# Fewer and regrouped idle matmuls, reordered loads, semaphores for drains, four gate buffers and a new order of pieces in a four-block network on eight cores

**Profile.** The page is one execution under the profiler, slowest core; times in us unless marked ns, Lnnn a source line. Parts: engine busy times, 40 slices in busy tenths (PEclk is TensorE's granted clock), DMA queues, the critical chain, the costliest instruction groups (busy, mean ns, idle before and its releaser), DMA issues. The chain is left out here.

```text
span 242.9 us, 6530 instructions; the slowest of 8 cores (238.2 to 242.9 us)
## 1 busy us (share of the span) xinstructions
PE 226.7 (93%) x2483; PEld 174.4 (72%) x2483; DVE 181.4 (75%) x538; ACT 148.1 (61%) x256; POOL 135.8 (56%) x148
## 2 busy tenths in 40 slices
PE   6688999999999889999999999998889999899994
PEld 2255976888586658789898897663765677789993
DVE  1488876787678888887777787987548975887775
ACT  3366437999777856374755643668511699756561
POOL 2143652597669668479656541534601099964851
PEclk9999999999999999999999999997958999999998
DMA  6997897000000004000000000000000000000000
GB/s 129 262 352 232 204 318 250 0 4 0 4 0 0 3 0 177 0 3 1 3 1 3 0 3 3 0 4 0 3 3 0 3 0 4 3 4 0 24 0 24
DMA packets 7038, 12.28 MB, mean 51 GB/s; under 512 B 2272, under 2 KB 5088, under 8 KB 6496
## 3 DMA queue, kind: packets, MB, share of 16 engines
q1 hardware_dynamic: 6144, 10.48, 13.9%
q10 hardware_dynamic: 864, 1.40, 2.4%
HBM read 11.61 MB, written 0.26 MB: 49 GB/s over the span
## 5 line engine op out<-in xcount | busy, mean ns | idle before, releaser
L697 POOL TENSOR_TENSOR work_mem<-work_mem 128x512 f16<-128x512 f32 (+1 forms) x59 | 66.8, 1143 | 44.5 <-ACT work_mem L856 44.5
L847 ACT ACTIVATE work_mem<-set 128x512 f32<-128x512 f32 (+1 forms) x60 | 34.5, 577 | 27.3 <-PE set L1448 24.8
L856 ACT ACTIVATE work_mem<-work_mem 128x512 f16<-128x512 f32 (+1 forms) x60 | 36.4, 614 | 15.3 <-DVE work_mem L1127 10.9
L1127 DVE TENSOR_TENSOR work_mem<-work_mem,set 128x512 f32<-128x512 f32 (+1 forms) x53 | 35.4, 669 | 9.8 <-ACT work_mem L847 4.6
L762 POOL TENSOR_TENSOR seq_mem<-work_mem,seq_mem 128x1024 f16<-128x1024 f32 x9 | 19.1, 2135 | 13.6 <-ACT seq_mem L937 13.1
L1504 PE MATMUL bO<-w2F1hi,work_mem 128*128 128x128 f16 x248 | 24.0, 219 | 0.1
L665 POOL TENSOR_TENSOR rstd<-vpe,neghalf 128x2 f32<-128x2 f32 x12 | 8.5, 707 | 22.5 <-DVE vpe L1015 22.4
L1146 DVE TENSOR_TENSOR work_mem<-work_mem,set 128x512 f32<-128x512 f32 (+1 forms) x24 | 15.4, 641 | 4.7 <-PE set L1483 3.5
L1188 DVE SCALAR_TENSOR_TENSOR x<-bO,rgate,x 128x128 f32<-128x128 f32 x56 | 16.9, 344 | 2.4 <-PE bO L1504 2.1
L1504 PEld LDWEIGHTS bO<-w2F1hi,work_mem 128*128 128x128 f16 x248 | 17.1, 98 | 1.1 <-DVE x L1188 0.3
L824 ACT ACTIVATE xn<-x,shift,rstd 128x128 f32<-128x128 f32 x24 | 10.5, 485 | 11.3 <-DVE shift L1029 11.3
(11 more groups left out here) (276 smaller groups left out, 596.4 us busy)
## 6 DMA issues: line engine op xcount, KB each, us to landing
conv_mem<-convw_dram SPq DMA_DIRECT2D x1, 2304.0 KB, 14.9
stage_mem<-w1g_dram SPq DMA_DIRECT2D x1, 1152.0 KB, 7.6
stage_mem<-w1u_dram SPq DMA_DIRECT2D x1, 1152.0 KB, 12.3
stage_mem<-w_dram SPq DMA_DIRECT2D x1, 1152.0 KB, 14.6
conv_mem<-spreadm_dram SPq DMA_DIRECT2D x1, 512.0 KB, 4.2
stage_mem<-w1g_dram SPq DMA_DIRECT2D x1, 448.0 KB, 11.3
stage_mem<-w_dram ACTq DMA_DIRECT2D x1, 448.0 KB, 11.9
stage_mem<-w1u_dram SPq DMA_DIRECT2D x1, 448.0 KB, 12.4
```

Source lines behind the costliest of these rows:

```text
L697: pool.tensor_tensor(ehh[1][:, g % HHDEEP, 0:w], eh[:, g % HDEEP, 0:w], ehh[0][:, g % HHDEEP, 0:w], ALU.subtract)\
L847: act.activation(eact[:, g % 2, 0:st.width], gate_of(g)[:, 0:st.width], func, scale=scale).then_inc(S["e_act_ready"], 1)
L856: act.activation(ehh[0][:, g % HHDEEP, 0:w], eh[:, g % HDEEP, 0:w], ACT.Copy).then_inc(S["e_hhi_ready"], 1)
L1127: return dve.tensor_tensor(dst, act_of(g), up, ALU.mult)
```

**Starting point.**

- time, median of 3 runs: 243.56 us (243.51 to 243.7)
- the profiled execution, slowest core's span: 242.9 us (cores: 238.2 to 242.9)
- TensorE (PE) busy: 226.7 us, 93%
- VectorE (DVE) busy: 181.4 us, 75%
- ScalarE (ACT) busy: 148.1 us, 61%
- GpSimd (POOL) busy: 135.8 us, 56%
- share of the chain of waits: PE, DVE, VectorE's queue (DVEq): 9%, 3%, 0%
- `sel` load: 352.0 KB, 8.0 us from issue to landing
- `ident` load: 64.0 KB, 8.1 us from issue to landing
- first chunk of `w1g`: 256.0 KB, 3.8 us from issue to landing

**Reference program.**

```python
def layernorm(x): return (x - mean(x)) / sqrt(var(x) + 1e-5)
def experts(x, Wr, W1, W3, W2):            # F0; F1 has a shared expert beside it
    w, idx = top2(softmax(x @ Wr.T))
    h = silu(x @ W1[e]) * (x @ W3[e])      # for every expert e
    return sum(gate[e] * (h @ W2[e]) for e in all_experts)
def attention(x, wq, wk, wv, wo):          # 16 heads of 8, rotary, slope per head
    s = rope(x @ wq.T) @ rope(x @ wk.T).T + slope * (k_pos - q_pos)
    return softmax(causal(s)) @ (x @ wv.T) @ wo.T
def mixer(u):                              # projection, causal conv with 4 taps, PReLU,
    ...                                    # chunked state-space sum, gate, norm, W_in3
for f in (F0, M, F0, F1, A, F1):           # x: (16, 256, 128) float32
    x = x + f(layernorm(x))
```

**Modification.**

- Loads: `ident` and `wr0` move from SyncE's queue to ScalarE's, behind the first chunk of `w1g`; `w1u`'s first chunk moves from ScalarE's queue to SyncE's, behind both halves of `x`; `w2`'s first chunk goes to ScalarE's queue.
- The table `sel`, which widens 16 gates to 1408 rows, is no longer loaded (128 x 1408 bf16). A 128 x 16 table is loaded instead, and GpSimd copies it 88-fold into `sel`.
- Drains of VectorE and GpSimd are replaced by waits of the engine on a semaphore that its own instructions count up.
- Idle matmuls after the start: 23 + 20 + 28 become 14 groups of 2. All now multiply a tile of zeros; before, the middle and late ones multiplied the identity and a mask. The 16 at the start stay.
- The activation's output has four buffers instead of two, in memory of its own.
- All planned times in `AT` are new, and so is the order of instructions on every engine.

```diff
-HDEEP, HHDEEP = 3, 4
+ADEEP, HDEEP, HHDEEP = 4, 3, 4
...
+IDLE = [
+        (0, 2), (0, 2), (0, 2), (0, 2), (0, 2), (12, 2), (12, 2), (12, 2), (42, 2), (42, 2), (42, 2), (42, 2), (42, 2), (42, 2)]
+
+AT = {
...
+    "whi": [5.89, 7.24, 9.34, 10.84, 15.01, 16.57],
+    "wlo": [6.54, 7.89, 14.13, 15.82, 20.03, 22.02],
...
+    "T": [5.05, 16.45, 38.45, 60.38, 67.79, 88.72, 98.84, 118.30, 132.46, 160.47, 181.30, 209.19],
...
+    "A": [11.30, 13.66, 16.46, 18.82, 20.42, 23.84, 28.64, 35.16, 40.01, 42.42, 46.55, 50.90, 74.08, 77.29, 78.81, 80.35, 83.92, 88.39, 91.51,
+        94.54, 96.04, 98.15, 100.63, 102.89, 103.56, 106.87, 109.24, 111.28, 113.31, 115.34, 117.37, 119.59, 121.63, 123.03, 126.05, 128.75,
+        130.78, 132.45, 137.83, 142.59, 146.99, 148.99, 184.21, 188.02, 190.35, 192.86, 195.80, 199.91, 203.11, 205.77, 207.80, 210.94, 212.24,
...
+    "down": [28.65, 30.23, 30.24, 32.51, 33.23, 33.90, 38.30, 54.76, 55.43, 56.10, 56.77, 57.44, 86.08, 89.72, 90.77, 91.50, 93.47, 94.15, 99.70,
+        102.16, 105.42, 106.15, 107.53, 108.85, 109.91, 111.94, 113.97, 116.01, 118.04, 119.60, 121.64, 124.71, 126.06, 128.76, 133.07, 136.46,
+        137.85, 140.13, 142.60, 150.20, 153.24, 156.88, 193.52, 197.33, 201.44, 204.43, 205.78, 207.81, 209.95, 213.56, 217.10, 218.47, 221.82,
+        223.80, 223.91, 226.55, 226.56, 227.09, 228.85, 229.54],
...
+    "project": [134.06, 163.19],
...
+    "idle": [9.13, 9.57, 10.00, 10.43, 11.29, 67.35, 67.78, 72.37, 166.99, 168.04, 175.15, 178.15, 178.59, 178.92],
+}
...
-        sel = sb("sel", [P, TILES["F0"] * P], BF16)
+        sel, selp = sb("sel", [P, TILES["F0"] * P], BF16), sb("selp", [P, E0], BF16)
...
-        eact, eh = work_mem.take([P, 2, 512]), work_mem.take([P, HDEEP, 512])
+        eact, eh = sb("eact", [P, ADEEP, 512]), work_mem.take([P, HDEEP, 512])
...
-        ROUTER, LATE_ROUTER = [("experts", experts), ("identb", identb)], [("wr1", wr["F1"]), ("rb", rb)]
+        ROUTER, LATE_ROUTER = [("selp", selp), ("experts", experts), ("identb", identb)], [("wr1", wr["F1"]), ("rb", rb)]
...
-            "A": [10.15, 11.69, 17.99, 20.77, 22.62, 25.48, 27.02, 38.62, 40.68, 42.22, 47.92, 53.16, 75.59, 80.32, 82.11, 87.16, 88.7,
-                90.25, 92.71, 97.1, 98.95, 101.74, 103.52, 105.72, 107.26, 110.01, 112.32, 114.3, 116.28, 118.51, 120.64, 122.62, 124.6,
-                126.58, 128.56, 130.1, 131.64, 133.62, 135.6, 139.14, 141.56, 148.94, 183.05, 186.95, 190.27, 192.91, 195.65, 200.46,
...
-            "down": [23.5, 24.16, 26.02, 28.44, 31.1, 31.76, 48.58, 56.88, 57.54, 58.2, 58.86, 59.55, 91.67, 93.37, 94.03, 94.69, 95.35,
-                96.11, 104.4, 106.27, 107.92, 109.35, 111.33, 111.99, 113.64, 115.62, 117.6, 119.83, 121.96, 123.94, 125.92, 127.9, 130.76,
-                132.96, 134.94, 137.17, 139.8, 142.22, 146.48, 151.84, 155.27, 156.94, 190.93, 199.8, 203.08, 205.95, 207.5, 209.48,
-                211.16, 213.99, 217.29, 219.93, 221.91, 223.23, 223.89, 227.19, 227.85, 229.17, 229.83, 231.11],
...
-            "project": [137.83, 167.56],
...
-        IDLE_MID = [(59.553, 12), (62.643, 4), (67.433, 3), (71.758, 1)]
-        IDLE_EARLY = [(8.603, 4), (10.148, 3), (12.348, 6), (14.483, 10)]
-        IDLE_LATE = [(152.998, 2), (157.608, 2), (159.538, 3), (161.638, 3), (164.618, 5), (175.353, 4), (177.698, 3), (179.448, 4),
-                     (181.908, 2)]
...
             sp.dma_start(x[:, 0:ST, :], x_dram[:, 0]).then_inc(x_loaded[0], 16)
-            load(sp, "wr0", wr["F0"], wr0_loaded)
-            load(sp, "ident", ident, ident_loaded)
             sp.dma_start(x[:, ST:2 * ST, :], x_dram[:, 1]).then_inc(x_loaded[1], 16)
+            load_first(sp, "w1u", 0)
             load_first(sp, "w1g", 1)
             load_first(sp, "w1u", 1)
-            load_first(sp, "w2", 0)
             load(sp, "convw", convw, conv_loaded)
...
-            def chain(ins):
-
-                ins.then_inc(pool_step, 1)
-                pool.drain()
+            class Chain:
+
+                done = 0
+
+                def link(self, ins):
+                    ins.then_inc(pool_step, 1)
+                    self.done += 1
+                    pool.wait_ge(pool_step, self.done)
+
+            ch = Chain()
 
...
+            def gates_widened():
+                yield AT["sel"][0]
+                pool.wait_ge(router_loaded, ALL_ROUTER)
+                pool.tensor_copy(sel[:, :].rearrange("p (e i) -> p e i", i=I0), selp[:, :].unsqueeze(2).broadcast_to([P, E0, I0])).then_inc(sel_ready, 1)
...
             load_first(act, "w1g", 0)
-            load_first(act, "w1u", 0)
-            load(act, "sel0", sel, sel_loaded)
+            load(act, "ident", ident, ident_loaded)
+            load(act, "wr0", wr["F0"], wr0_loaded)
             for n, dst in ROUTER:
                 load(act, n, dst, router_loaded)
+            load_first(act, "w2", 0)
             load_first(act, "w2", 1)
...
-                    if g >= 2:
-                        act.wait_ge(S["e_h_ready"], g - 1)
+                    if g >= ADEEP:
+                        act.wait_ge(S["e_h_ready"], g - ADEEP + 1)
                     func, scale = (ACT.Tanh, 0.5 / WSCALE) if g in BY_TANH else (ACT.Silu, 1.0 / WSCALE)
-                    act.activation(eact[:, g % 2, 0:st.width], gate_of(g)[:, 0:st.width], func, scale=scale).then_inc(S["e_act_ready"], 1)
+                    act.activation(eact[:, g % ADEEP, 0:st.width], gate_of(g)[:, 0:st.width], func, scale=scale).then_inc(S["e_act_ready"], 1)
...
+
                 def add(self, ins):
                     ins.then_inc(dve_step, 1)
+                    self.done += 1
 
                 def join(self):
-                    dve.drain()
+                    dve.wait_ge(dve_step, self.done)
...
                         dve.tensor_scalar(lg, ps, 1.0 / WSCALE, None, ALU.mult).then_inc(misc_sem(use), 1)
-                        dve.drain()
+                        misc_wait(dve, use, 1)
...
-            def zero_products(n):
+            def zero_products(bank, n):
 
                 for _ in range(n):
-                    nc.tensor.matmul(idle_bank[:, :], gT[:, 0:P], gT[:, :], start=True, stop=True)
-
-            zero_products(FILL_START)
+                    nc.tensor.matmul(bank, zeros[:, 0:P], zeros[:, :], start=True, stop=True)
+
+            zero_products(idle_bank, FILL_START)
             pe.wait_ge(ident_loaded, 16)
 
-            def idle_early():
-                for at, n in IDLE_EARLY:
-                    yield at
-                    zero_products(n)
-
-            def idle_mid():
-
-                for at, n in IDLE_MID:
-                    yield at
-                    pe.wait_ge(attn_loaded, ALL_ATTN)
-                    wait_gate_bank(pe, NSEQ * PER_STAGE["F0"])
-                    for _ in range(n):
-                        nc.tensor.matmul(gate_bank, identb[:, :], maskq[:, :], start=True, stop=True)
-
-            def idle_late():
-
-                for at, n in IDLE_LATE:
-                    yield at
-                    wait_gate_bank(pe, NSEQ * (PER_STAGE["F0"] * 2 + PER_STAGE["F1"]))
-                    for _ in range(n):
-                        nc.tensor.matmul(gate_bank, identb[:, :], maskq[:, :], start=True, stop=True)
+            def idle():
+
+                for i, (g, n) in enumerate(IDLE):
+                    yield AT["idle"][i]
+                    if g:
+                        wait_gate_bank(pe, g)
+                    zero_products(gate_of(g), n)
 
```

More of the change, by code:

```diff
@@ L84 @@
 F1_FIRST = next(g for g, st in enumerate(STEPS) if st.kind == "F1")
+IDLE = [
+        (0, 2), (0, 2), (0, 2), (0, 2), (0, 2), (12, 2), (12, 2), (12, 2), (42, 2), (42, 2), (42, 2), (42, 2), (42, 2), (42, 2)]
+AT = {
+    "sel": [7.58],
+    "whi": [5.89, 7.24, 9.34, 10.84, 15.01, 16.57],
+    "wlo": [6.54, 7.89, 14.13, 15.82, 20.03, 22.02],
+    "rhi": [5.79],
+    "rlo": [6.03],
+    "mixhi": [31.92],
+    "mixlo": [36.38],
+    "tap": [20.43, 24.62, 26.45, 35.95],
+    "taphi": [26.22, 26.76, 31.53, 38.50],
+    "taplo": [32.45, 37.62, 38.71, 38.72],
+    "rate": [23.08],
+    "latehi": [32.90, 34.37, 48.64, 55.99, 57.45, 58.92, 62.47, 63.93, 82.68],
+    "latelo": [38.32, 53.67, 60.35, 61.95, 66.48, 79.71, 81.31, 82.91, 99.72],
+    "weights_hi": [30.20],
+    "weights_lo": [42.09],
+    "stats": [0.70, 10.08, 34.89, 58.67, 64.14, 84.62, 95.38, 110.16, 129.75, 158.59, 175.58, 206.51],
+    "rstd": [0.24, 11.11, 35.92, 59.70, 65.83, 85.66, 96.41, 113.58, 130.79, 159.62, 176.61, 207.55],
+    "shift": [6.12, 13.89, 37.38, 60.43, 67.07, 87.58, 97.78, 114.32, 131.64, 160.58, 178.81, 208.66],
+    "xn": [6.48, 15.53, 37.74, 60.79, 67.43, 87.94, 98.42, 114.72, 132.13, 161.14, 180.95, 209.02],
+    "T": [5.05, 16.45, 38.45, 60.38, 67.79, 88.72, 98.84, 118.30, 132.46, 160.47, 181.30, 209.19],
+    "xhi": [7.89, 17.41, 39.62, 62.19, 69.68, 89.37, 99.89, 120.94, 133.53, 162.82, 182.58, 210.41],
```

(150 more changed lines are left out.)

99 lines of the change are left out of this document (removed), and 43 rows, old and new, of the table AT.

**Outcome.** Slower: a run takes 4.2% more time than it did.

The changed kernel takes 253.66 us (median of 4 runs, 253.02 to 254.15) for 243.55 us of the kernel before: a ratio of 1.0418, 95% interval 1.0394 to 1.0443. It is 10.1 us slower. The profiled execution took 253.02 us, with cores of 245.8 to 251.2 us. Every core is longer than the longest one before (242.9 us), so the loss is not that of one unlucky core.

What follows compares the result with a forecast made beforehand. TensorE, busy for 93% of the span, was taken to set the time. The terms summed as 243.56 - 1 (identity) - 2 (idle matmuls) - 1 (order, buffers) + 1 (clock) = 240.6 us, 8 in 10 between 236.5 and 245.0.

Steps and rivals of the forecast that it cites:

- The identity comes earlier: At the start, TensorE's 2.16 us wait for the identity shrinks and 352 KB are not loaded: 1 us gained.
- 43 idle matmuls fewer: Inside the program, 71 idle matmuls become 28, 9.3 us of TensorE time; 2 us gained where they held up real work.
- 1 us lost to the clock: Late idle matmuls go from 28 to 12; one core of eight meets half as much low clock again: 1 us lost.
- The clock term: The 1 us loss expected from fewer late idle matmuls, with a half-clock stretch priced at some 2 us.
- New order and four gate buffers: ScalarE can run ahead and the planned last down products come 1.6 us earlier: 1 us gained beyond the other terms.
- Semaphores for drains: Semaphore waits in place of drains gain nothing, since VectorE's queue has 0% of the chain of waits.
- The other side as it was named: Fewer idle matmuls bring two further half-clock stretches, late or early, 4 to 5 us, ending at 244.9 us; slower overall 0.21.

**Why the prediction was wrong: two causes, one of them not looked for.**

The forecast was 240.6 us, faster; measured were 253.66 us for 243.55, slower by 10.1 us (ratio 1.0418, interval 1.0394 to 1.0443).

**The main cause is the new queueing of the loads.** With only the loads put back in the changed kernel, it took 249.54 us beside 247.54 of the kernel before, measured with it: 2.0 us of loss remained of 10.1 (2.1 us by the slowest of cores 0 to 3, 244.0 for 241.9). With only the new loads and the table built on chip put into the kernel before, it took 256.93 us beside 247.54: 9.4 us more (9.0 by cores 0 to 3). The mechanism is in the traces. In the change `w2`'s first chunk and the small identity and router loads leave SyncE's queue, so its 2304 KB of convolution weights start while the router's small tables are still under way on ScalarE's queue. The two queues take turns (223 and 220 packets from 8 to 13 us, 20 and 21 from 12 to 13 us), and the one's packets are up to 18432 bytes and the other's 256 or less. `identb` lands at 16.1 to 20.6 us for 9.9 to 13.9, GpSimd stands for 9.9 us (core 0) or 14.2 us (core 1) before its table copy and VectorE for 4.4 or 5.6 us before an index search, and TensorE has a hole of 6.4 or 6.1 us. The mixer's first dt product starts at 46.9 to 51.8 us over the eight cores, for 44.1 to 45.9 before. When SyncE waits for the tables before it queues the convolution weights, with all else as changed, `identb` lands at about 12 us and the kernel is at 251.53 beside 247.54 (246.0 us by the slowest of cores 0 to 3, for 251.6 of the changed kernel and 241.9 of that before). GpSimd's wait exists only because the table is now built on chip from these loads; how much of the loss needs both, the late loads and the copy that waits for them, was not taken apart.

Point by point:

- *The identity comes earlier, 1 us gained.* The identity does come earlier (5.1 us for 9.9 on core 0) and its wait is gone. The step failed in what it left out: the other loads. It asked which transfer ends last now, and not which would end last once the order is changed. The bytes saved (352 KB) did not help the tables behind the large rows. The first stage, counted 1 us shorter, came out longer: the mixer's first dt product starts 2.0 us later on core 0 and 5.9 us later on core 7. With the loads put back it starts at 42.6 to 44.4 us on cores 0 to 3 for 44.4 to 45.6 before, so about the gain that was counted is there once the loads do not spoil it.
- *43 idle matmuls fewer, 2 us gained, and 1 us lost to the clock.* The sign of the sum is wrong. With the kernel before cut from 71 to 28, in places of its own order and with nothing else changed, it took 5.3 us more (ratio 1.0217, interval 1.0173 to 1.026). The price of 0.216 us each was right, but whatever the 43 had held up, leaving them out lost more by the clock than it gave. Without them the granted clock of core 0 fell from 1.00 to 0.86 from 60 to 84 us and from 0.72 to 0.64 from 174 to 186 us. The clock term looked at the late idle matmuls only and put nothing on those in the mixer, where that kernel lost 1.6 to 2.9 us. It was also sized from core 0 alone, the worst one of before, by the 4.7 us between its span and core 3's, of which 1.1 us was there already at the first dt product (45.6 us for 44.5).
- *New order and four gate buffers, 1 us gained.* Not seen in the whole. With the loads put back, the order with 28 idle matmuls still took 2.0 us more than the kernel before. In it TensorE's transposes of the mixer's rows come where nothing fills the 2.5 us until VectorE has normalised them, and the clock halves behind that hole; from the first dt product to the start of the mixer's last products core 0 takes 47.0 us for 42.8 before. Eleven idle matmuls in that one hole bring 45.3 us (0.9 to 1.7 us less on each of the eight cores), and the kernel with the loads put back and these eleven takes 243.99 us for 243.21 of before (ratio 1.0039, interval 1.0009 to 1.0069). So these two repairs take back nearly all of the 10.1 us. That the planned times end 1.6 us earlier was no evidence: they order the instructions, and hold neither the landing of loads nor the clock.
- *Semaphores for drains: nothing.* Not isolated, nor were the four buffers; what either is worth stays open. The reason given, that VectorE's queue has 0% of the chain of waits, covered only the end: the chain was followed back no further than 207.67 us.
- *The other side as it was named*, two further half-clock stretches, 4 to 5 us, and 244.9 us, had one true cause in it and did not hold the larger one, the late tables.

The parts do not add up (9.4 and 5.3 us alone in the kernel before, 10.1 together); both were measured in the old order, and why they do not is not shown. In the changed kernel itself the traces place the loss: on core 7, one of its two slowest, the first stage ends 5.9 us later, the mixer takes 3.8 us more, and what follows takes 153.0 us for 153.9. Putting the loads back takes away the first of these; the second, the holes in the mixer and the clock behind them, stays (46.7 to 47.5 us for 42.7 to 42.8). How far it is the order and how far the missing idle matmuls is open: thinned to 28, the old order lost 1.6 to 2.9 us there.

On core 0 the granted clock is 0.50 from 64 to 68 us, behind a hole of 2.5 us, and 1.00 where eleven idle matmuls fill it. The Trainium skill, "TensorE: Matmul & The Clock Gate", section "Part 1: The HAM clock gate", says of the clock that "the default state is throttled, and activity releases the throttle"; these two traces agree.

**What to carry to other kernels.**

When loads are moved between queues, list for each early consumer the last transfer it waits for, and what runs on the other queue at that time: here a load with rows of 18432 bytes starved one of 32 KB with rows of 256. Put large late weights behind the small early tables, with a wait if they are in different queues, and let an in-order engine wait only for the table that it reads (here one semaphore covered three; splitting it was not tried). Take idle matmuls away only where the timeline shows them in the way; eleven in one hole of 2.5 us held the clock and delayed nothing, and 42 more in other places cost 4.3 us on cores 0 to 3. A list of planned times that ends earlier is no forecast of the time.

**What was unexpected of the hardware.**

- A 32 KB load took 17.4 us from issue to landing (6.6 us on the slowest core with the loads queued as before), beside 2304 KB with 18432-byte rows in the other queue; with these held back until it had landed it took 8.6 to 9.2 us. From 8 to 13 us the two queues moved 223 and 220 packets, and 1.60 and 0.02 MB.
- Matmuls of zeros by zeros hold the clock too: eleven of them kept it at 1.00 from 56 to 68 us where it had been 0.83 (core 0). A hole of 2.1 us in the same kernel was followed by a lower clock on six cores and by none on two.
- Idle matmuls at half clock cost more: ten took 3.83 us on core 1 of the changed kernel from 13.10 us on, where the clock from 12 to 16 us was 0.60, and 2.32 us on core 0 at 1.00.
